# Attention over four batches: other sets of chunks, a first set of four, ten split units, row terms on ScalarE

**Profile.** One profiled execution on the slowest core, in us unless ns is written; L12 is line 12 of the kernel. 1 busy time (PEld: TensorE's weight loads), 2 busy tenths in 40 slices (PEclk: granted clock), 3 DMA queues, 4 the chain that ended last, 5 costly groups with the idle time before them and its releaser, 6 DMA issues.

```text
span 134.1 us, 2363 instructions
## 1 busy us (share of the span) xinstructions
PE 127.2 (95%) x791; PEld 112.6 (84%) x791; DVE 100.5 (75%) x171; ACT 77.3 (58%) x130; POOL 52.2 (39%) x44
## 2 busy tenths in 40 slices
PE   5999999997699999999999999999999999999992
PEld 5996887885587888999898888899998999988991
DVE  0568979998999878989689999866987898240421
ACT  4045587889967995546647886378576335321000
POOL 5053050390007797305646696015739421003000
PEclk9999999999999999999999999999999999999999
DMA  4970000013896599886971898699846988869702
GB/s 134 274 297 0 0 5 0 0 42 78 200 213 142 154 214 204 206 218 145 214 211 58 204 211 191 187 223 216 197 141 156 215 200 222 200 145 211 219 20 98
DMA packets 9711, 21.01 MB, mean 157 GB/s; under 512 B 2378, under 2 KB 4196, under 8 KB 9700
## 3 DMA queue, kind: packets, MB, share of 16 engines
q1 hardware_dynamic: 8960, 20.59, 60.6%
q10 hardware_dynamic: 740, 0.28, 0.8%
HBM read 4.07 MB, written 2.11 MB: 46 GB/s over the span
## 4 chain that ended last, share of the span: by engine, by line
PE 85%; DVE 7%; issue 3%; ACT 2%; POOL 0%; DVEq 0%; POOLq 0%
PE ACC L450 27%; PE S L367 9%; PE S L368 9%; PE S L371 9%; PE A L347 5%; PE S L311 5%; PE ACC L421 3%; PE ACC L423 3%; PE ACC L422 3%; PE S L406 3%; DVE blocks L791 3%; DVE s_sb L782 2%; PE ACC L477 1%; PE A L477 1%; PE A L323 1%
## 5 line engine op out<-in xcount | busy, mean ns | idle before, releaser
L782 DVE TENSOR_SCALAR_CACHE_REDUCE s_sb<-S,row_term 128x1024 f32<-128x1024 f32 x32 | 40.8, 1275 | 10.8 <-PE S L371 10.7
L596 ACT ACTIVATE s_sb<-s_sb,rowmin 128x1024 f32<-128x1024 f32 x32 | 36.9, 1152 | 13.1 <-DVE s_sb L782 10.8
L450 PE MATMUL ACC<-pT,v 128*128 128x128 f32 (+1 forms) x256 | 38.3, 302 | 0.2 <-DVE rden_bc L811 0.2
L450 PEld LDWEIGHTS ACC<-pT,v 128*128 128x128 f32 x256 | 34.3, 191 | 2.5 <-issue 0.4
L791 DVE STREAM_TRANSPOSE blocks<-s_sb 128x1024 f32<-128x1024 f32 x28 | 34.7, 1239 | 0.0
L367 PE MATMUL S<-h_hi,g_hi 128*128 128x512 f32 x64 | 28.1, 438 | 0.3 <-issue 0.3
L368 PE MATMUL S<-h_lo,g_hi 128*128 128x512 f32 x64 | 25.1, 393 | 0.0
L956 POOL TENSOR_TENSOR p_lo<-pT,p_hi 128x1024 fp32r<-128x1024 f32 x8 | 19.1, 2392 | 9.8 <-ACT p_hi L615 9.8
L371 PE MATMUL S<-h_hi,g_lo 128*128 128x512 f32 x64 | 19.9, 392 | 0.0
L942 POOL TENSOR_TENSOR xb<-rden_bc,xb 128x512 f32<-128x512 f32 (+1 forms) x7 | 8.4, 1201 | 16.4 <-DVE rden_bc L811 16.4
L371 PEld LDWEIGHTS S<-h_hi,g_lo 128*128 128x128 f32 x64 | 12.0, 188 | 2.8
(11 more groups left out here) (107 smaller groups left out, 169.0 us busy)
## 6 DMA issues: line engine op xcount, KB each, us to landing
pT<-blocks SPq DMA_DIRECT2D x112, 128.0 KB, 2.4
rden_bc<-row_store SPq DMA_DIRECT2D x6, 256.0 KB, 3.5
x_sb<-x SPq DMA_DIRECT2D x1, 1024.0 KB, 6.2
out<-xb SPq DMA_DIRECT2D x4, 256.0 KB, 2.9
out<-xb SPq DMA_DIRECT2D x7, 128.0 KB, 2.9
x_sb<-x SPq DMA_DIRECT2D x2, 256.0 KB, 3.0
x_sb<-x SPq DMA_DIRECT2D x1, 512.0 KB, 4.1
w_in<-weights ACTq DMA_DIRECT2D x2, 128.0 KB, 3.5
```

The source lines that it names most:

```text
L450: last = pe.matmul(to, v[:, b % 3, t, :], probs[:, :, t, :], start=(t == 0), stop=(t == KT - 1))
L596: act.activation(s_sb[:, c % 3, :], s_sb[:, c % 3, :], ACT.Exp, bias=rowmin[:, c % CH:c % CH + 1], scale=-1.0, accum_out=den[:, n % 2, k:k ...
L782: dve.tensor_scalar(s_sb[:, c % 3, :], S[:, c % 2, :], row_term[:, b % 2, i:i + 1], None, ALU.add, ALU.min, accum_out=rowmin[:, i:i + 1]). ...
```

**Timings so far.**

| what | value |
|---|---|
| time, median of 2 runs | 136.48 us (136.15 to 136.80) |
| the profiled execution's own time | 135.9 us |
| its span | 134.1 us |
| TensorE busy | 127.2 us (95%) |
| VectorE busy | 100.5 us (75%) |
| ScalarE busy | 77.3 us (58%) |
| GpSimd busy | 52.2 us (39%) |
| granted TensorE clock | 9 tenths or more in all 40 slices |
| chain that ended last, by engine | PE 85%, DVE 7%, issue 3%, ACT 2% |
| block transposes on VectorE | 28, 1,239 ns each |
| score drains on VectorE | 32, 1,275 ns each |
| exponentials on ScalarE | 32, 1,152 ns each |
| remainders of split units on GpSimd | 8, 2,392 ns each |
| moves of blocks | 112 transfers of 128 KB, 2.4 us from issue to landing |

**Task.**

```python
B, C, N = 4, 128, 32 * 32                 # 8 groups of 16 channels
h = group_norm(x, w, b)                   # per batch and group, eps 1e-5
q = qw @ h + qb; k = kw @ h + kb; v = vw @ h + vb
attn = softmax(q.T @ k / sqrt(C), axis=-1)      # N x N for each batch
out = x + pw @ (v @ attn.T) + pb
```

**Modification.**

- The sets have 4 4 4 4 4 4 2 4 2 chunks in place of 2 4 4 4 4 4 4 4 2; none spans two batches.
- TensorE transposes the first four chunks (two before), and multiplies them in eight parts in steps 6 to 11. The second pair of chunks is kept in a part of pT.
- The split units are units 2 and 3 of sets 1 to 5: ten in place of eight.
- A set of two chunks between moved sets is multiplied in two units over all four quarters.
- ScalarE takes the row terms from VectorE; GpSimd normalises batch 1, which ScalarE did; VectorE scales the first batch's group statistics, which GpSimd did. The statistics of half of batch 1 and one halving of g are moved to other places in the order.
- The steps in which denominators are turned, values are rounded and biases added are moved with the sets. Stores of the last sets are issued after the last set's moves.

```diff
...
-SETS = (2, 4, 4, 4, 4, 4, 4, 4, 2)
-FIRST_SET_STEPS = (4, 5, 6, 9)
-FIRST_DIVIDED = 11
+SETS = (4, 4, 4, 4, 4, 4, 2, 4, 2)
+FIRST_SET_STEPS = (6, 7, 8, 9, 10, 10, 11, 11)
+FIRST_DIVIDED = 13
...
-TURN_STEPS = (3, 10, 11, 15, 19, 23, 27)
-ROW_STEPS = (4, 10, 12, 15, 20, 23, 28)
+TURN_STEPS = (5, 10, 13, 18, 21, 25, 27)
+ROW_STEPS = (6, 11, 14, 19, 22, 26, 28)
...
-SPLIT_UNITS = ((1, 2), (1, 3), (3, 0), (3, 2), (3, 3), (5, 0), (5, 2), (5, 3))
-SPLIT_SETS = (1, 3, 5)
-ROUND_V_STEPS = (9, 15, 23)
+SPLIT_UNITS = tuple((n, u) for n in (1, 2, 3, 4, 5) for u in (2, 3))
+ROUND_V_STEPS = (9, 16, 24)
...
-    FIRST_QUARTERS = {FIRST[n] + 7: SPLIT_UNITS.index((n, 0)) for n in (3, 5)}
-    SECOND_QUARTERS = {FIRST[n] + 6 + u: SPLIT_UNITS.index((n, u)) for n in (3, 5) for u in (2, 3)}
+    ROUND_STEPS = {FIRST[n] + 6 + u: r for r, (n, u) in enumerate(SPLIT_UNITS)}
...
+        second_pair = pT[:, 0, 0:2 * N].rearrange("p (t d q) -> p t d q", t=KT, d=2)
+        def pair_view(c):
+            return (second_pair if c in (2, 3) else pair_T)[:, :, c % 2, :]
...
                     sp.wait_ge(chan_ready, 3)
+                    sp.wait_ge(part_done, SETS[0])
...
                     spread_rows(n)
-                store_set(n - 2)
-            store_set(LS - 2)
+                if n < LS - 2:
+                    store_set(n - 2)
+            for n in range(LS - 4, LS - 1):
+                store_set(n)
...
             store_chunk(1)
-            sp.wait_ge(stored, 16 * (NS + 1 + sum(crosses(n) for n in range(NS))))
+            sp.wait_ge(stored, 16 * (NS + 1))
...
                     pe.wait_ge(v_ready, VP)
-                for t in range(KT // NQ * k, KT // NQ * (k + 1)):
-                    last = pe.matmul(sums[0], v[:, 0, t, :], pair_T[:, t].rearrange("p d q -> p (d q)"),
-                                     start=(t == 0), stop=(t == KT - 1))
-                if k == 1 or k == 3:
+                pair, quarter = k // NQ, k % NQ
+                probs = (pair_T, second_pair)[pair]
+                to = sums[0][:, PN * pair:PN * (pair + 1)]
+                for t in range(KT // NQ * quarter, KT // NQ * (quarter + 1)):
+                    last = pe.matmul(to, v[:, 0, t, :], probs[:, t].rearrange("p d q -> p (d q)"), start=(t == 0), stop=(t == KT - 1))
+                if quarter % 2 == 1:
...
                 part, half = u // 2, u % 2
-                b = FIRST[n] // CH + (half if crosses(n) else 0)
-                if half == 0 or crosses(n):
+                b = FIRST[n] // CH
+                if half == 0:
                     pe.wait_ge(v_ready, VP * (b + 1))
-                if half == 0:
...
                         pe.wait_ge(normed_ready, n)
-                    for a in (2 * part, 2 * part + 1):
+                    for a in range(NQ) if SETS[n] == 2 else (2 * part, 2 * part + 1):
                         pe.wait_ge(moved[n % 2][a], MOVED * ((n + 1) // 2))
-                to = last_sums[part] if n == LS - 1 else sums[n][:, UW * part:UW * (part + 1)]
-                to = to.rearrange("p (a n) -> p a n", a=2)
-                probs = moved_view(n)[:, 2 * part:2 * (part + 1)]
-                tiles = range(PT * half, PT * (half + 1))
-                if crosses(n):
-                    cs = slice(2 * Q * half, 2 * Q * (half + 1))
-                    to, probs, tiles = to[:, :, cs], probs[:, :, :, cs], range(KT)
-                for t in tiles:
+                if SETS[n] == 2:
+                    to, probs = sums[n].rearrange("p (a n) -> p a n", a=NQ), moved_view(n)
+                else:
+                    to = last_sums[part] if n == LS - 1 else sums[n][:, UW * part:UW * (part + 1)]
+                    to = to.rearrange("p (a n) -> p a n", a=2)
+                    probs = moved_view(n)[:, 2 * part:2 * (part + 1)]
+                for t in range(PT * half, PT * (half + 1)):
...
                     transpose_probs(c - 1)
-                if c in FIRST_SET_STEPS:
-                    first_set_part(FIRST_SET_STEPS.index(c))
+                for k in range(len(FIRST_SET_STEPS)):
+                    if c == FIRST_SET_STEPS[k]:
+                        first_set_part(k)
...
                 act.wait_ge(neg_mean_ready, 2)
-                act.activation(pT[:, 0, 0:N], x_sb[:, 2, :], ACT.Identity, accum_out=chan_sums[:, 0:1]).then_inc(sums_ready, 1)
+                act.activation(pT[:, 0, 2 * N:3 * N], x_sb[:, 2, :], ACT.Identity, accum_out=chan_sums[:, 0:1]).then_inc(sums_ready, 1)
...
                 act.wait_ge(sums_ready, 3)
-                act.activation(pT[:, 0, 0:N], x_sb[:, 2, :], ACT.Square, bias=chan_sums[:, 1:2], accum_out=chan_sums[:, 2:3])\
+                act.activation(pT[:, 0, 2 * N:3 * N], x_sb[:, 2, :], ACT.Square, bias=chan_sums[:, 1:2], accum_out=chan_sums[:, 2:3])\
...
                 n = VSPLIT[k]
-                act.copy(v[:, b % 3, VFIRST[k]:VFIRST[k] + n, :],
-                         A1[:, 0:PW1 * n].rearrange("p (t c) -> p t c", t=n)[:, :, 0:P]).then_inc(v_ready, 1)
+                tiles = A1[:, 0:PW1 * n].rearrange("p (t c) -> p t c", t=n)
+                act.copy(v[:, b % 3, VFIRST[k]:VFIRST[k] + n, :], tiles[:, :, 0:P]).then_inc(v_ready, 1)
+                if b > 1:
+                    act.wait_ge(rowmin_ready, CH * (b - 1))
+                act.activation(row_term[:, b % 2, VFIRST[k]:VFIRST[k] + n], tiles[:, :, P], ACT.Identity, bias=row_const).then_inc(row_ready, 1)
...
-            def round_v(k):
-                b = FIRST[SPLIT_SETS[k]] // CH
+            def round_v(b):
                 act.wait_ge(v_ready, VP * (b + 1))
-                if k > 0:
-                    act.wait_ge(part_done, FIRST[SPLIT_SETS[k - 1]] + GC)
-                    act.wait_ge(v_lo_ready, k)
+                if b > 0:
+                    act.wait_ge(part_done, CH * b)
+                    act.wait_ge(v_lo_ready, b)
...
                     copy_v(b, 1)
-                if c in FIRST_QUARTERS:
-                    round_probs(FIRST_QUARTERS[c])
...
                     normalize_hi(b + 1, 0, HALVES)
-                if i == 4 and b < L:
+                if i == 4 and 0 < b < L:
...
                     copy_pair(c - 1)
-                if c in SECOND_QUARTERS:
-                    round_probs(SECOND_QUARTERS[c])
+                if c in ROUND_STEPS:
+                    round_probs(ROUND_STEPS[c])
...
                     round_v(ROUND_V_STEPS.index(c))
-                if c == FIRST[1] + LAG:
-                    round_probs(0)
-                    round_probs(1)
...
-            def row_terms(b, k):
-                n, t0 = VSPLIT[k], VFIRST[k]
-                tiles = A1[:, 0:PW1 * n].rearrange("p (t c) -> p t c", t=n)
-                dve.wait_ge(v_ready, VP * b + k + 1)
-                if b > 1:
-                    dve.wait_ge(rowmin_ready, CH * (b - 1))
-                dve.tensor_scalar(row_term[:, b % 2, t0:t0 + n], tiles[:, :, P], row_const, None, ALU.add).then_inc(row_ready, 1)
...
             group_var(0)
-            half_stats(1, 0)
...
             dve.wait_ge(cols_loaded, 16)
+            dve.wait_ge(rstd_ready, 1)
+            dve.tensor_tensor(gscale[:, :], rstd[:, :], cols[:, GNW:GNW + 1], ALU.mult).then_inc(gscale_ready, 1)
...
             dve.tensor_scalar(h[:, cs0], x_sb[:, 0, cs0], gscale[:, :], gshift[:, :], ALU.mult, ALU.add).then_inc(h0_ready[0], 1)
+            half_stats(1, 0)
...
                 drain_scores(c)
-                if late == 0:
-                    row_terms(b, 1)
-                if late == 2:
-                    row_terms(b, 2)
-                if i == 7 and b < L:
-                    row_terms(b + 1, 0)
+                if c == 2:
+                    split_g(0, 1)
...
                     invert_denominators(FIRST.index(c) - 1)
-                if late == 1:
+                if late == 1 and b > 0:
...
             invert_denominators(LS)
+            divide(LS - 3)
...
                 pool.tensor_tensor(rstd[:, :], gvar[:, :], minus_half[:, :], ALU.pow).then_inc(rstd_ready, 1)
+                if b == 0:
+                    return
...
                     group_scale(b + 1)
-                if c in (1, 3, 6, 7):
-                    add_bias((1, 3, 6, 7).index(c))
-                if c - 1 in ROUND_V_STEPS:
-                    split_v(ROUND_V_STEPS.index(c - 1))
-                if c in FIRST_QUARTERS:
-                    split_probs(FIRST_QUARTERS[c])
-                if c in SECOND_QUARTERS:
-                    split_probs(SECOND_QUARTERS[c])
-                if c == FIRST[1] + LAG:
-                    split_probs(0)
-                    split_probs(1)
+                if c == 2:
+                    pool.wait_ge(gshift_ready, 2)
+                    pool.wait_ge(v_psum, VP)
+                    pool.tensor_scalar(h[:, :], x_sb[:, 1, :], gscale[:, :], gshift[:, :], ALU.mult, ALU.add).then_inc(h_ready, 1)
+                if c in (1, 5, 6, 7):
+                    add_bias((1, 5, 6, 7).index(c))
...
                     split_h(b + 1)
```

(24 more changed lines are left out.)

**Predicted.** The prediction took TensorE as the limit where the change acts. Its terms, -0.7 - 0.6 - 0.3 + 1.8 = +0.2 us on 136.5 us, were given as a forecast of 136.5 us, range 134.7 to 138.0 us.

**After the run.** The kernel now needs 2.6% more time.

The changed kernel takes 140.19 us (median of 11 runs, 139.01 to 143.10), the kernel before 136.01 us (10 runs, 135.31 to 136.80). The ratio is 1.0265, with a 95% interval from 1.0227 to 1.0303: slower by 3.6 us. It is taken from the undisturbed executions, of the changed kernel the six with 139.01 to 140.19 us, whose mean granted clock is 0.997 to 1.000 and whose spans are 137.3 to 138.5 us. The profiled execution is not among them: it took 142.19 us, its span is 140.3 us, and its mean clock 0.988, as TensorE's granted clock fell for a while in the tail. So some 2.4 us of its span are no part of the 3.6 us.

A forecast was written before the change was run, and what follows sets the result against it.

The forecast's parts named there:

- The tail: Last moved set: its moves, waiting for chunk 23's unit, start 2.7 us later; part is absorbed, 1.8 us stay (1.4 to 2.7).
- The savings: TensorE's forecast gains before the end: -0.7 us from sets, -0.6 us from split units, -0.3 us from the early steps.
- the way to the faster side: Moves land sooner once the queue is free, the end costs only 0.5 us, early steps gain 1 us: 135.0 us.
- Sets inside one batch: On TensorE, twelve units turn from sets across two batches (1.79 us each) to one batch (1.73 us): 0.7 us less.
- two more split units: Two more units become split ones, leaving TensorE's chain at 1.4 us each: 0.6 us saved.
- GpSimd's extra work: Two more splits and one normalisation on GpSimd should stay hidden; no time was added for them.
- The early stretch: Sixteen more transposes (1.8 us) in steps 4 and 5 push products into idle time in steps 7 and 8: 0.3 us less.
- The shorter start: Start of the kernel: expected to be shorter, counted within the 0.3 us gain of the early steps, without its own size.

**Why the prediction was wrong.**

The prediction said 136.5 us (134.7 to 138.0), no change within 2%. Measured were 140.19 against 136.01 us, slower by 3.6 us at the ratio of 1.0265.

**The main cause** is that the transfers which move the transposed blocks of the last moved set (chunks 26 to 29) start too late, because of the short set of two chunks that now stands just ahead of it: 118.47 us in place of 112.25 us in the profiles. TensorE, which multiplies these blocks next, then stands idle in the tail. Two causes of this are shown in the time, and each is worth about half:

- The buffer of the moved blocks. The transfers waited for the products of chunk 23, which read the buffer they go to. With a place of its own for the short set's moved blocks that wait went, the transfers started at 115.44 us, and the ratio fell from 1.0265 to 1.0136.
- The queue that issues the transfers. A set of two chunks is moved by sixteen transfers as one of four is, and they hold the queue for 10.0 us all the same. With places of their own for the short set's transposed and moved blocks the transfers still started only at 115.22 us, 2.0 us after their data were ready and right behind the queue's earlier work; the ratio was 1.0189, and 1.0156 where the start was put back to its old order besides. With eight of the sixteen short transfers left out besides, they started at 113.67 us, as soon as their data were ready, and the ratio was 1.0012.

A third wait is seen in the profile, but no gain from taking it away is shown. VectorE stood 4.14 us at the block transpose of chunk 26 until the blocks of chunks 20 to 23 had been moved. With the short set's transposed blocks in a place of their own, the stand went and the last transfers started at 116.93 us, 1.5 us earlier, but the ratio was 1.0255. In the profile of the kernel in which only the moved blocks had a place of their own, this wait was still there, the stand was 1.76 us, and the steps behind it were no slower than without it.

**The tail, sized at +1.8 us (1.4 to 2.7), is the step that failed.** One mechanism was named, the wait for the products of chunk 23. In the kernel before, that wait alone cost 2.4 us of span in the one execution at full clock, inside the forecast's range. Left out was that the short set's sixteen issues fill the queue just ahead of the last moves; this was in no term. The whole tail measured about 3.4 us: that is the step from the ratio of 1.0012, where the moves started with their data and TensorE didn't wait for them, to 1.0265. In the profiles the last moves start 6.2 us later than before, where 2.7 us were forecast: 3.15 us come with the wait alone, 1.5 us went when VectorE's stand was taken away, and of the rest 1.3 us are steps that ran behind: 0.6 us up to chunk 27, and 0.7 us from there to chunk 31, where even the kernels without the stand take 12.65 to 12.67 us against 11.99 us before. What costs these 0.7 us was not tested.

**The savings, sized at -1.6 us in all, are the other step that failed.** The same kernel at the ratio of 1.0012 holds all the other terms of the sum and is 0.2 us slower than the kernel before (between 0.2 us faster and 0.5 us slower), where -0.7 - 0.6 - 0.3 us were forecast. So of the 3.4 us between the sum's +0.2 us and the measured +3.6 us, about half is the tail and about half are savings that did not come. Neither half alone makes the kernel slower by over 2%: with the tail at 3.4 us the sum gives 138.3 us. The sum as written also gives 136.7 us and not 136.5 us, and the way to the faster side 134.7 us and not 135.0 us; neither slip matters here.

**Sets inside one batch, 0.7 us, and two more split units, 0.6 us less.** From chunk 10 to chunk 27 the changed kernel gained 0.65 us in its profile, and the kernels derived from it 0.20 to 0.55 us, where 1.3 us were promised. Part of the reason is in the chain: units inside one batch held it for 1.83 and 1.96 us where the sum had 1.73 for all of them; and TensorE waited 0.5 us for a remainder that GpSimd delivered late, in the changed kernel and in all five derived from it, though the prediction called GpSimd's extra work hidden. Nothing was run on the rest of this difference.

**The early stretch, sized at -0.3 us.** It cost 0.8 us: from the drain of chunk 0 (VectorE's reading of its scores) to that of chunk 10 the kernel before took 27.50 us, the changed one 28.33 us, and the five derived from it 28.35 to 28.38 us. The sixteen additional transposes were to fill 1.9 us of idle time between 30 and 36 us. The idle time fell by 1.0 us only; of what is left 0.9 us is a wait of the value tiles for a remainder of VectorE, which was there before as well. The shorter start did not come either: the first drain was at 13.50 us before and at 13.28 to 14.07 us in five profiles with the changed start; putting the old start back gave 13.51 us. Why the stretch costs more than before was not tested.

**The clock was left out, and it is not what makes the 3.6 us**: the six executions behind that figure have a mean granted clock of 0.997 to 1.000. In other executions it comes on top. In the profiled one, after 1.49 and 1.90 us without work, TensorE ran from 127 to 130 us at a granted clock of 0.50, and its first two units of the last set took 5.38 us where they take 3.69. With the wait for chunk 23 alone put into the kernel before, three of four executions had a mean clock of 0.975 to 0.988 and spans 2.4 to 3.9 us longer than the fourth. The Trainium skill, "TensorE: Matmul & The Clock Gate", under "What's actually happening", says that the array falls back to 1.2 GHz when the engine has been idle and that activity lifts it again; the trace agrees, as the granted clock of 0.50 follows the idle times and the clock is back at 0.98 in the microsecond from 130 us, with the engine busy. One execution of 143.10 us shows a mean clock of 1.000, and nothing here says what it lost.

**Extra work of GpSimd and ScalarE as the main cause** is refuted: with all their extra work kept, and only the short set's blocks in places of their own and eight of its transfers left out, the last moves started at 113.67 us and the time was that of the kernel before. That this work took part of the savings is not excluded.

**What to carry to other kernels.**

When sets of work rotate through two buffers, shortening one set brings the next user of each buffer closer in time. Check every buffer that the sets share, and write down for the last set when its data are ready, when its buffer is free, and when the queue that carries it is free: here the last two each cost about half of the loss. Count the issues on the queue, not only the bytes: a half set in as many transfers held it as long. A saving on paper is worth only what the chain gives back: here three small terms promised 1.6 us, and in sum none of it came. And in a tail where the matrix engine sets the pace, a wait of 2 us can cost more than its length, as the clock fell behind it in three of four executions.

**What the runs showed of the hardware.**

- Sixteen moves of 64 KB held their queue for 10.02 us in the changed kernel, sixteen of 128 KB for 10.04 us, and eight of 64 KB held it for 4.95 us: 0.62 to 0.63 us each for both sizes, with the DMA engines 45% busy for the small ones and 86% for the large in two stretches compared. Other groups of sixteen took up to 10.8 us (64 KB) and 11.6 us (128 KB). The Trainium skill, "DMA: Bandwidth & Descriptors", under "Anatomy of one DMA — SWDGE (gpsimd) path", puts the sequencer's dispatch at about 50 ns and descriptor generation at "small, variable", for a transfer issued from GpSimd. The moves here are issued by the queue SP, with 32 partitions each, and for them the measured 0.62 us decides, far above the 50 ns.
- An idle time of TensorE of 1.9 us, 9 us after one of 1.5 us, was followed by 1 us at a granted clock of 0.81 and 3 us at 0.50. One of 2.44 us was not followed by a fall in the profiled execution, while the mean clock fell in three others of the same kernel. The same program thus has spans 2.4 to 3.9 us apart.
